# A two-layer graph network on one core: two gather tables stored one after the other instead of together

## The diff under test

table_b's columns of the weights no longer stand beside table_a's in one matmul of 512 columns: TensorE makes all of table_a (256 columns each, two chunks of nodes to a bank), then all of table_b. ScalarE copies table_a out of the banks; VectorE copies table_b out and adds the bias `mb1`, loaded to all partitions, so that the bias now sits in table_b and the two one-row matmuls for each chunk are gone. Each table is stored once it is complete; GpSimd gathers the four tiles of group 0 from table_a after the first store and from table_b after the second. VectorE does the norm before it casts the indices and splits them into their parts; ScalarE takes its Sqrt before the split of the weights. On TensorE `turn_ends` stands between the tables, `spread_ends` behind them, and `turn_starts` behind the node updates.

```diff
...
@@ -194,11 +190,10 @@
 
         splits = [
             (w1_sb[:, :, :].rearrange("p k n -> p (k n)"), w1_hi, w1_lo),
-            (b1_row[:, :], b1_hi[:, :], b1_lo[:, :]),
             (u_node[:, :, :], u_node_hi[:, :, :], u_node_lo[:, :, :]),
             (w2_sb[:, :, :], w2_hi[:, :, :], w2_lo[:, :, :]),
         ]
-        W1_SPLITS = 2
+        W1_SPLITS = 1
 
 
         ld_x = sem("ld_x")
...
@@ -324,8 +321,8 @@
             sp.dma_start(dst_i, dst_cols).then_inc(ld_idx, 16)
             sp.dma_start(src_i, src_cols).then_inc(ld_idx, 16)
             sp.dma_start(w1_sb[:, :, :], mW1[0:2 * D, :].rearrange("(k p) n -> p k n", p=P)).then_inc(ld_w1, 16)
-            sp.dma_start(b1_row[:, :], mb1).then_inc(ld_w1, 16)
             loads = [
+                (b1_all[:, :], mb1.partition_broadcast(P)),
                 (w1e_sb[0:ED, :], mW1[2 * D:2 * D + ED, :]),
                 (w1e_sb[ED:P, :], mW1[2 * D:2 * D + ED, :]),
                 (u1_sb[:, :, :], uW1.rearrange("(k p) n -> p k n", p=P)),
@@ -353,9 +350,10 @@
             load_edges(0, 0)
             load_edges(1, 1)
 
-            sp.wait_ge(tab_ready, NC)
-            sp.dma_start(table_a.rearrange("(c p) n -> p c n", p=P), tab_sb[:, :, 0, :]).then_inc(tab_stored, 16)
-            sp.dma_start(table_b.rearrange("(c p) n -> p c n", p=P), tab_sb[:, :, 1, :]).then_inc(tab_stored, 16)
+            sp.wait_ge(tab_a_ready, NC // 2)
+            sp.dma_start(table_a.rearrange("(c p) n -> p c n", p=P), tab_sb[:, :, 0, :]).then_inc(tab_a_stored, 16)
+            sp.wait_ge(tab_b_ready, NC // 2)
+            sp.dma_start(table_b.rearrange("(c p) n -> p c n", p=P), tab_sb[:, :, 1, :]).then_inc(tab_b_stored, 16)
             for i in range(GROUPS // 2 - 1):
                 for b in range(2):
 
...
@@ -399,36 +396,42 @@
             for k, (whole, hi, lo) in enumerate(splits):
                 if k == W1_SPLITS:
 
-                    pool.wait_ge(ld_w, 16 * 14)
+                    pool.wait_ge(ld_w, 16 * 15)
                     nc.gpsimd.tensor_tensor(u_node[:, 0, :], u1_sb[:, 0, :], u1_sb[:, 2, :],
                                             ALU.add).then_inc(u_node_ready, 1)
                 pool.wait_ge(w_hi_ready, k + 1)
                 nc.gpsimd.tensor_tensor(lo, whole, hi.bitcast(F32), ALU.subtract).then_inc(w_lo_ready, 1)
             pool.wait_ge(ld_idx, 32)
 
-            pool.wait_ge(tab_stored, 32)
-
-            def gather(g):
-
-                b = g % 2
+            pool.wait_ge(tab_a_stored, 16)
+
+            def gather_a(g, t):
+
+                b, tile = g % 2, g * GT + t
+                nc.gpsimd.indirect_dma_start(
+                    got[:, b, t, 0, :], None, table_a,
+                    bass.IndirectOffsetOnAxis(ap=ends_i[:, 0, tile:tile + 1], axis=0),
+                ).then_inc(ga_done[b][t], 16)
+
+            def gather_b(g, t):
+
+                b, tile = g % 2, g * GT + t
+                nc.gpsimd.indirect_dma_start(
+                    got[:, b, t, 1, :], None, table_b,
+                    bass.IndirectOffsetOnAxis(ap=ends_i[:, 1, tile:tile + 1], axis=0),
+                ).then_inc(gb_done[b][t], 16)
+
+            for t in range(GT):
+                gather_a(0, t)
+            pool.wait_ge(tab_b_stored, 16)
+            for t in range(GT):
+                gather_b(0, t)
+            for g in range(1, GROUPS):
                 if g >= 2:
                     pool.wait_ge(z1t_psum, KH * (g - 1))
                 for t in range(GT):
-                    tile = g * GT + t
-                    nc.gpsimd.indirect_dma_start(
-                        got[:, b, t, 0, :], None, table_a,
-                        bass.IndirectOffsetOnAxis(ap=ends_i[:, 0, tile:tile + 1], axis=0),
-                    ).then_inc(ga_done[b][t], 16)
-                    nc.gpsimd.indirect_dma_start(
-                        got[:, b, t, 1, :], None, table_b,
-                        bass.IndirectOffsetOnAxis(ap=ends_i[:, 1, tile:tile + 1], axis=0),
-                    ).then_inc(gb_done[b][t], 16)
-
-            gather(0)
-            gather(1)
-
-            for g in range(2, GROUPS):
-                gather(g)
+                    gather_a(g, t)
+                    gather_b(g, t)
 
             nc.gpsimd.tensor_tensor(xb_sb[:, :, :], x_sb[:, :, :],
                                     ub3_all[:, :].unsqueeze(1).broadcast_to([P, NC, D]), ALU.add).then_inc(xb_ready, 1)
@@ -436,12 +439,14 @@
 
         @block.tensor
         def _(pe):
-            pe.wait_ge(consts_pool, 8)
-
-            pe.wait_ge(ends_ready, 1)
-            for half in range(2):
-                mm = nc.tensor.transpose(bank[4][:, half * P:(half + 1) * P], dst_f[:, half * P:(half + 1) * P], ident[:, :])
-            mm.then_inc(ends_turned, 1)
+            pe.wait_ge(consts_pool, 7)
+
+            def turn_ends():
+
+                pe.wait_ge(ends_ready, 1)
+                for half in range(2):
+                    mm = nc.tensor.transpose(bank[4][:, half * P:(half + 1) * P], dst_f[:, half * P:(half + 1) * P], ident[:, :])
+                mm.then_inc(ends_turned, 1)
 
             def spread_ends():
 
@@ -481,31 +486,35 @@
                     mm.then_inc(ht_psum, 1)
 
             pe.wait_ge(w_lo_ready, W1_SPLITS)
+            def table_rows(which, c):
+
+                if which == 0 and c % HC == 0:
+                    pe.wait_ge(h_lo_ready, c // HC + 1)
+                if which == 1 and c % 2 == 0:
+                    pe.wait_ge(tab_a_ready, c // 2 + 1)
+                to = tab_bank[c // 2][:, (c % 2) * H:(c % 2 + 1) * H]
+                part = slice(c * P, (c + 1) * P)
+                cols = slice(which * H, (which + 1) * H)
+                nc.tensor.matmul(to, h_hi[:, part], w1_hi[:, cols], start=(c % 2 == 0), stop=False, skip_group_check=True)
+                nc.tensor.matmul(to, h_hi[:, part], w1_lo[:, cols], start=False, stop=False, skip_group_check=True)
+                mm = nc.tensor.matmul(to, h_lo[:, part], w1_hi[:, cols], start=False, stop=True, skip_group_check=True)
+                if c % 2 == 1:
+                    mm.then_inc(tab_psum, 1)
+
             for c in range(NC):
-                if c == 0 or c == 3:
-
-                    pe.wait_ge(h_lo_ready, 1 if c == 0 else 2)
-                if c >= 4:
-                    pe.wait_ge(tab_ready, c - 3)
-                if c == 3:
-                    spread_ends()
-                if c == 6:
-                    turn_starts()
-                to = tab_bank[c % 4][:, :]
-                part = slice(c * P, (c + 1) * P)
-                nc.tensor.matmul(to, h_hi[:, part], w1_hi[:, :], start=True, stop=False, skip_group_check=True)
-                nc.tensor.matmul(to, h_hi[:, part], w1_lo[:, :], start=False, stop=False, skip_group_check=True)
-                nc.tensor.matmul(to, h_lo[:, part], w1_hi[:, :], start=False, stop=False, skip_group_check=True)
-                nc.tensor.matmul(to[:, 0:H], one_r[:, :], b1_hi[:, :], start=False, stop=False, skip_group_check=True)
-                nc.tensor.matmul(to[:, 0:H], one_r[:, :], b1_lo[:, :], start=False, stop=True,
-                                 skip_group_check=True).then_inc(tab_psum, 1)
+                table_rows(0, c)
+            turn_ends()
+            for c in range(NC):
+                table_rows(1, c)
+            spread_ends()
+
             def update_of_node(k):
 
                 m, n = k // NH, k % NH
                 if k == 0:
                     pe.wait_ge(w_lo_ready, len(splits))
 
-                    pe.wait_ge(tab_ready, NC)
+                    pe.wait_ge(tab_b_ready, NC // 2)
                 if k >= 2:
                     pe.wait_ge(uh_ready, k - 1)
                 to = bank[k % 2][:, :]
@@ -642,6 +651,7 @@
                     scatter(g - 1, 1 - b, 3)
 
 
+            turn_starts()
             list_more()
             pe.wait_ge(uh_ready, KH * NH)
 
@@ -718,17 +728,19 @@
 
         @block.scalar
         def _(act):
-            act.wait_ge(ld_w1, 32)
+            act.wait_ge(var_ready, 1)
+            nc.scalar.activation(root[:, 0, :], root[:, 0, :], ACT.Sqrt).then_inc(std_ready, 1)
+            act.wait_ge(ld_w1, 16)
             for whole, hi, lo in splits[0:W1_SPLITS]:
                 nc.scalar.copy(hi, whole).then_inc(w_hi_ready, 1)
-            act.wait_ge(consts_pool, 8)
-            nc.scalar.copy(one_r[:, :], ones_row[:, :])
-            act.wait_ge(var_ready, 1)
-            nc.scalar.activation(root[:, 0, :], root[:, 0, :], ACT.Sqrt).then_inc(std_ready, 1)
             for n in range(NH):
                 act.wait_ge(ht_psum, n + 1)
                 nc.scalar.activation(h_hi[:, n * HB:(n + 1) * HB], bank[n][:, :], ACT.Relu).then_inc(h_hi_ready, 1)
-            act.wait_ge(ld_w, 16 * 14)
+            for pair in range(NC // 2):
+                act.wait_ge(tab_psum, pair + 1)
+                nc.scalar.copy(tab_sb[:, 2 * pair:2 * pair + 2, 0, :],
```

(58 more changed lines are left out.)

## The program it belongs to

```python
# x (1024, 128), src, dst (32768,) sorted by dst, edge_attr_64 (32768, 64), all float32 / int32
def _mlp3(x, W1, b1, W2, b2, W3, b3):
    h = jax.nn.relu(x @ W1 + b1)
    h = jax.nn.relu(h @ W2 + b2)
    return h @ W3 + b3

h = jnp.maximum(_layernorm(x), 0.0)
# layer 0
nodes_i, nodes_j = h[src], h[dst]
messages = _mlp3(jnp.concatenate([nodes_i, nodes_j, edges], axis=1), mW1, mb1, mW2, mb2, mW3, mb3)
summed = segment_sum(messages, src) + segment_sum(messages, dst)
paired = h.reshape(-1, 2, 32, 128)
attention = concatenate([paired[:, 0] - paired[:, 1], paired[:, 1] - paired[:, 0]], axis=1).reshape(-1, 128)
x = x + _mlp3(jnp.concatenate([h, summed, attention], axis=1), uW1, ub1, uW2, ub2, uW3, ub3)
# layer 1
h = jnp.maximum(_layernorm(x), 0.0)
x = x + gelu(gcn(h, src, dst, W, b))     # with self loops, norm by 1/sqrt(degree)
```

## Baseline

| what | before |
|---|---|
| time, median of 3 runs | 933.87 us (929.36 to 940.96) |
| the profiled execution, own time | 930.35 us |
| its span | 928.6 us |
| PE busy | 809.1 us (87%) |
| DVE busy | 631.1 us (68%) |
| ACT busy | 484.0 us (52%) |
| POOL busy | 604.5 us (65%) |
| chain that ended last | PE 59%, another core or an unknown queue 19%, ACT 13%, issue 5% |
| table_a and table_b, 1024 KB each, issue to landing | 4.6 us, 8.9 us |

### Profiler output for the unedited kernel

One profiled execution on the slowest core, in us unless ns is written; L12 is line 12 of the kernel. 1 busy time (PEld: TensorE's weight loads), 2 busy tenths in 40 slices (PEclk: granted clock), 3 DMA queues, 4 the chain that ended last, 5 costly groups with the idle time before them and its releaser, 6 DMA issues.

```text
span 928.6 us, 13327 instructions
## 1 busy us (share of the span) xinstructions
PE 809.1 (87%) x4262; PEld 628.7 (68%) x4262; DVE 631.1 (68%) x1449; ACT 484.0 (52%) x649; POOL 604.5 (65%) x532
## 2 busy tenths in 40 slices
PE   5738979897979989797979899888979899799897
PEld 3426757676757767676767577666767677677667
DVE  5717668676757767686758576767758587675745
ACT  3205656465646466564656365555656365566441
POOL 3176868777776768687767777567777778777000
PEclk9867999998998989898989989899989999999999
DMA  4343333333333333333333333233333333333000
GB/s 136 109 118 97 109 91 115 95 108 113 98 102 97 111 102 109 91 117 99 97 114 97 102 97 118 86 93 108 102 114 97 99 96 108 113 102 92 1 1 23
DMA packets 42311, 90.02 MB, mean 97 GB/s; under 512 B 11009, under 2 KB 17666, under 8 KB 42242
## 3 DMA queue, kind: packets, MB, share of 16 engines
q0 software_dynamic: 24576, 67.14, 24.9%
q1 hardware_dynamic: 17666, 22.03, 7.8%
HBM read 86.51 MB, written 2.62 MB: 96 GB/s over the span
## 4 chain that ended last, share of the span: by engine, by line
PE 59%; another core or an unknown queue 19%; ACT 13%; issue 5%; DVE 2%; DMA 2%; DVEq 0%; POOL 0%; SPq 0%; ACTq 0%; POOLq 0%
PE bank L575 18%; PE bank L554 14%; PE bank L564 12%; ACT dist L756 7%; PE bank L542 4%; PE bank L536 4%; ACT h_hi L744 2%; PE bank L585 2%; ACT h_sb L750 2%; PE bank L703 2%; DMA table_b<-tab_sb 1%; ACT m_hi L763 1%; PE bank L662 1%; PE bank L496 1%
## 5 line engine op out<-in xcount | busy, mean ns | idle before, releaser
L418 POOL DMA_INDIRECT tab_sb<-table_a,ends_i x256 | 308.1, 1204 | 165.2 <-issue 67.7
L422 POOL DMA_INDIRECT tab_sb<-table_b,ends_i x256 | 286.2, 1118 | 78.2 <-issue 78.2
L915 DVE TENSOR_SCALAR inc<-dist,half_gap,times 128x1024 fp32r<-128x1024 f16 x256 | 209.1, 817 | 146.6 <-ACT dist L756 125.7
L756 ACT ACTIVATE dist<-iota_h,neg_mid 128x1024 f16<-128x1024 f16 x256 | 293.5, 1148 | 0.0
L750 ACT ACTIVATE h_sb<-bank,b_sb 128x512 f32<-128x512 f32 x128 | 87.3, 683 | 264.4 <-PE bank L554 141.5
L564 PE MATMUL bank<-w_sb,h_sb 128*128 128x128 f32 x1024 | 146.6, 304 | 52.0 <-ACT h_sb L750 51.8
L575 PE MATMUL bank<-inc,m_hi 128*128 128x512 f32 x512 | 179.6, 433 | 0.0
L564 PEld LDWEIGHTS bank<-w_sb,h_sb 128*128 128x128 f32 x1024 | 137.9, 217 | 58.1 <-ACT h_sb L750 58.1
L575 PE MATMUL bank<-inc,m_lo 128*128 128x512 f32 x512 | 165.7, 406 | 0.0
L542 PEld LDWEIGHTS bank<-ident,tab_sb 128*128 128x128 f32 x512 | 61.2, 146 | 110.5 <-DVE tab_sb L955 62.8
L964 DVE TENSOR_SCALAR oh_key<-iota_h,key_f,minus_base 128x258 bf16<-128x258 f16 x330 | 132.0, 400 | 0.0
(11 more groups left out here) (170 smaller groups left out, 572.0 us busy)
## 6 DMA issues: line engine op xcount, KB each, us to landing
e_raw<-edge_attr_t SPq DMA_DIRECT2D x128, 128.0 KB
tab_sb<-table_a,ends_i POOLq DMA_INDIRECT x256
tab_sb<-table_b,ends_i POOLq DMA_INDIRECT x256
table_a<-tab_sb SPq DMA_DIRECT2D x1, 1024.0 KB, 4.6
table_b<-tab_sb SPq DMA_DIRECT2D x1, 1024.0 KB, 8.9
x_sb<-x SPq DMA_DIRECT2D x1, 512.0 KB, 4.4
w_sb<-mW SPq DMA_DIRECT2D x2, 256.0 KB, 3.4
out<-oh_key SPq DMA_DIRECT2D x4, 128.0 KB, 1.8
```

The source lines that it names most:

```text
L418: nc.gpsimd.indirect_dma_start(got[:, b, t, 0, :], None, table_a, bass.IndirectOffsetOnAxis(ap=ends_i[:, 0, tile:tile + 1], axis=0),).then ...
L422: nc.gpsimd.indirect_dma_start(got[:, b, t, 1, :], None, table_b, bass.IndirectOffsetOnAxis(ap=ends_i[:, 1, tile:tile + 1], axis=0),).then ...
L756: nc.scalar.activation(dist[:, t, :], iota_h[:, :], ACT.Abs, bias=neg_mid[:, bass.ds(g * GT + t, 1)]).then_inc(dist_ready, 1)
L915: nc.vector.tensor_scalar(inc[:, t, :], dist[:, t, :], half_gap[:, tile], times[:, tile], ALU.is_equal, ALU.mult).then_inc(inc_ready, 1)
```

## Expected

The prediction took VectorE's window list to bound the changed head and TensorE to set the pace from 100 us on. Taking 9 us off the head gave 933.87 - 9 = 925 us, range 912 to 935.

## Measured

Change in run time: -1.4%.

The changed kernel takes 925.87 us (median of 10 runs, 918.12 to 937.7); the kernel before took 936.93 us in the same series (10 runs, 929.36 to 944.4). The ratio is 0.9855, 95% interval 0.9814 to 0.9897: faster by 1.0 to 1.9%, which is within 2%. The chip has a second, slower state, and every ratio here is taken from the runs outside it, so it is not the quotient of the two medians. Two single traces, 928.6 and 920.8 us long, show 7.8 us of the gain. The repeats of either kernel spread over 15 to 20 us, so one span alone says little about a difference of 5 us; the times of the steps in the head can be read from a trace one by one.

The account below looks back on a forecast made before the run.

Parts of the forecast that it names:

- the early gathers would run ahead of what can use them: Head: first rows of both tables here by 35 to 38 us, some 15 us earlier, but that wait stops being last.
- VectorE's own chain: Head, window starts to end of window list: 12.4 us, starting near 30 us behind both tables and all node updates.
- The second sum: Head, second pair sum of the first group: near 44.5 us against 52.69, so 8 to 9 us off the head.
- A gain at the head should reach the end about once: From 100 us on TensorE sets the pace, unedited, so time saved up to the first edge group should shorten the whole.
- this stretch: Behind the pair sums, 13.52 us on an unknown queue: kept as is; if it shrinks, the gain could reach 20 us.
- The total: Whole kernel: 933.87 - 9 = 925 us, range 912 to 935; within 2% given 0.89.
- The other side, 953 us by a slower loop: Loop: each of 64 groups costs 0.3 us more, head gains nothing, 953 us; slower by over 2% given 0.03.

## Looking back

### Why the prediction was right, and where it was off

**The measured outcome and its cause.** The kernel fell from 936.93 to 925.87 us, ratio 0.9855 (0.9814 to 0.9897). The main cause is that TensorE finishes the two tables in 8.4 us instead of 16.4: about 6.0 of these 8.0 us were one-row matmuls that added the bias and the late starts behind them, 2.1 were window work that now stands behind the tables. Both pair sums of the first group (the additions of the gathered rows, behind which its messages start) are then done at 46.85 us instead of 53.38. Leaving the bias matmuls out of the kernel before, and changing nothing else (its output then lacks the bias), put the sums at 46.70 and the time at 0.9908 (0.9865 to 0.995). Putting them back into the changed kernel put the sums at 53.53 and the time at 0.992 (0.9875 to 0.9965); that interval overlaps the changed kernel's, so of these two it is the first that shows the effect on the time.

**That the early gathers would run ahead of what can use them: right.** The prediction said rows by 35 to 38 us and a first sum near 43.5, held by VectorE's own chain, which lists the windows. The last gather of group 0 was issued at 34.01 and the first sum started at 43.44, its last idle time ended by "issue" and no longer by a DMA. With both stores and all gathers moved back behind the tables, 6.8 us later, the sums were done at 43.99 us, 2.9 earlier and not later. The ratio was 0.9888 (0.9842 to 0.9934), so the time alone would not exclude a loss of a few us. At the sums, the part of the change that its description names first brings nothing.

**The second sum: the step that was mis-sized.** It was put at 44.5 and started at 46.16; 8 to 9 us off the head were forecast, and 6.5 came at the second sum, 4.1 at the first. The chain itself was well sized: the prediction had it start near 30 us and take 12.4, and it ran from 29.21 to 40.76. The start was right for another reason than the one given. The prediction had it wait for TensorE's `turn_starts` behind the node updates; TensorE was through with that by 28.6 us, and VectorE's own steps, without a gap from 22.24 on, set the 29.21. What was missed is 2.0 us of "issue" on VectorE between the sums. The prediction took the sums to follow the list at once; with ten copies added to VectorE's chain they did. Why they do not in the changed kernel stays open.

**"A gain at the head should reach the end about once": true for the most part, not as a law.** A delay of 12.1 us at the sums, made with twenty copies added to VectorE's chain, cost 8.2 us by medians (11.5 by ratios), and one of 5.2 us, made with ten, cost nothing measurable (ratio 0.9863, 0.9805 to 0.992). Behind the sums lies a stretch in which ScalarE waits for results of TensorE though the records of those matmuls have ended: 13.5 us before the change. The prediction named this stretch, kept it as it was, and put its shrinking at up to 11 us of gain. In the changed kernel it went to 11.2 us, so keeping it was near enough. Whether its shrinking would be a gain is doubtful: with the twenty copies the longest such wait was 3.4 us and the first messages came only 1.6 us later than in the changed kernel, but by the ninth group the delay was back at 7.7 us.

**The total.** 925 was forecast with 912 to 935. The change of 9 us is near the measured one, 11 us by medians and 13.6 by the ratio, but partly by luck, since two errors cancel: the sums gained 2 us less than forecast, and another part of the gain does not sit at the sums. With the bias back on TensorE the sums come no earlier than before the change, and yet that kernel is 0.8% (0.35 to 1.25%) faster than the one before. What of the rest of the change does this, the order on TensorE, the norm ahead of the casts (the tables start 0.9 us earlier) or the copies shared between two engines, was not told apart and stays open.

**The other side, 953 us by a slower loop: did not happen.** The fear was that gathers and VectorE meet in another phase and each of the 64 groups takes 0.3 us more. TensorE is busy 178.41 us of 200 in mid-run, against 178.82, and the whole kernel is faster.

### What to carry to other kernels

Before work is started earlier, find what ends last once that work is out of the way. Here the gathers started 16.2 us earlier and the sums behind them 4.1 and 6.5, because a serial chain of small steps on another engine stood right behind the gathers and had not moved. A one-row matmul that adds a bias costs at least the time of a full one of its width (0.50 + 0.22 us for a pair of 256 columns here, where a full one took 0.21, and 0.31 + 0.12 against 0.12 at the faster clock), and the next matmul starts 0.3 or 0.2 us late behind it. If the copy out of PSUM runs on an engine that can add, the bias costs nothing there (2.77 us for four copies with the add, 0.69 each, as without). And test a gain at the head with a delay: its timeline shows at once what is last. For what reaches the end the delay must be clear of the noise; here 5 us could not be read in the time, and 12 could.

### What the runs showed of the hardware that was not expected

- TensorE's results were held up early in the group work. The unattributed wait of ScalarE lasted 13.5 us in the kernel before, 11.2 in the changed one and in the one with the bias back on TensorE, 15.8 with the late stores, 12.1 without the bias. With 20 copies in the list, where TensorE began on the groups some 15 us later, the longest up to 92 us was 3.4; with 10 copies 5.6. The granted clock of the changed kernel was 0.53 from 70 to 80 us, at the end of that wait and behind it. The wait is not the head's alone: it comes back about every 51 us through the loop, before and after the change (in the kernel before at 115.81, 166.55, 216.69 and 267.91 us, 7.2 to 7.9 us each), and such waits are 19 and 17% of the chain. What holds the results up was not found. These later waits begin 5 to 7 us behind every second 16 KB transfer of one instruction queue (in the kernel before at 109.1, 160.7, 212.0 and 263.3 us); whether that is the cause was not tested.
- Where a trace has no record of the clock, the profile's views show 1.00, and that is no reading. From 10 to 20 us the granted clock is given as 1.00 in the kernel before, while its matmuls of 512 columns follow each other by 0.43 us, the pace of 1.2 GHz; from about 24 us they follow by 0.23 us, the pace of 2.4 GHz. The first record of the clock in that trace begins at 23.91 us. In the changed kernel it begins at 17.96 us, and there the matmuls of 256 columns go from 0.21 to 0.12 us. TensorE had been at work since 11 us before the change and since 10 us after it. The Trainium skill, "TensorE: Matmul & The Clock Gate", section "Wait — 56ns, not 53.3ns?", gives 426.7 and 215.7 ns for 512 columns at the two levels; the 0.43 us agrees, and the 0.23 us lies a little above.
- The granted clock fell to half while TensorE was at work. With the bias back on TensorE it is busy 10.00 of the 10 us from 20 to 30 us, all small matmuls in a row; the clock falls at 22.2 us, and its mean there is 0.61. The changed kernel without these one-row matmuls, busy 8.38 us in the same window, kept 1.00. What made it fall was not found.
- Two stores of 1 MB issued together landed 4.6 and 8.9 us after issue; the first gather waited for both. Issued 3.2 us apart, the first landed after 4.9 us. Issued 9.9 us apart, in the kernel with the bias back on TensorE, they took 4.5 and 7.0 us, so the second was slow even though the first had landed; gathers from the first table ran in the meantime.
